# Experts' first step moved into step (16, 0) of the last attention steps

## The edit

Unit 0 begins beside step (16, 0), behind that step's own instructions, and each later unit one step sooner. Fourteen units instead of thirteen lie beside attention steps. The three units with the table's parts are 14 to 16 instead of 13 to 15, and so one unit, 17, instead of two lies between them and unit 18, the first that needs the second table. The waits of GpSimd that hang on unit numbers move with them, and two waits are added for banks that attention still holds.

```diff
             for p, r in LAST_STEPS:
-                beside = p * STEPS + r > PAIRS * STEPS and r < 6 + 8 * (p == PAIRS)
-                if beside:
+                beside = p >= PAIRS and r < 6 + 8 * (p == PAIRS)
+                if beside and q > 0:
                     ahead(q, q % NBUF, q // NBUF)
                 step(p, p % 2, r)
+                if beside and q == 0:
+                    ahead(q, q % NBUF, q // NBUF)
                 if beside:
                     blocks(q)
                     q += 1
...
             def last_rows(p, r):
-                unit = (p - PAIRS) * STEPS + r - 1
+                unit = (p - PAIRS) * STEPS + r
...
                     wait(pe, "up_ok", q - 2)
+                    if q == 1:
+                        pe.wait_ge(s["exp_ok"], PAIRS * STEPS)
...
                     wait(pe, "z_ok", 2 * v if v <= TWO else 2 * v - 2)
+                    if v == 0:
+                        pe.wait_ge(s["o_ok"], PAIRS * STEPS)
```

## What the kernel has to compute

```python
# _layernorm: (x - mean) / sqrt(var + 1e-5) over the last axis
x = x + xattn(layernorm(x), ctx_1024, W_qkv, W_out, b_out)    # x, ctx: (32, 128, 128)
x = x + moe(layernorm(x), Wg, bg, Wgu, bgu, Wd, bd)
# xattn: 16 heads of 64; softmax(q k^T / 8) v, then @ W_out + b_out
# moe, for each of the 4096 tokens t:
logits = xt @ Wg.T + bg                       # 16 experts
top_vals, top_idx = top_k(logits, 2); rw = softmax(top_vals)
gu = xt @ Wgu[e] + bgu[e]; gate = min(gu[0::2], 7); up = clip(gu[1::2], -7, 7)
out_e = ((up + 1) * gate * sigmoid(1.702 * gate)) @ Wd[e] + bd[e]
out = sum over the 2 chosen experts of rw * out_e
```

## Baseline

| what | value |
|---|---|
| time, median of 3 runs | 596.41 us (596.07 to 597.79) |
| profiled execution: time, span | 595.26 us, 593.5 us |
| PE (TensorE) busy | 520.1 us, 88% |
| DVE (VectorE) busy | 521.5 us, 88% |
| ACT (ScalarE) busy | 482.1 us, 81% |
| POOL (GpSimd) busy | 465.1 us, 78% |
| `results<-z,stage`, the indirect DMAs of the experts' results on POOL | 72 of 1000 ns |

### Profiler output for the unedited kernel

One profiled execution on the slowest core, in us unless ns is written; L12 is line 12 of the kernel. 1 busy time (PEld: TensorE's weight loads), 2 busy tenths in 40 slices (PEclk: granted clock), 3 DMA queues, 4 the chain that ended last, 5 costly groups with the idle time before them and its releaser, 6 DMA issues.

```text
span 593.5 us, 20076 instructions
## 1 busy us (share of the span) xinstructions
PE 520.1 (88%) x6712; PEld 443.9 (75%) x6712; DVE 521.5 (88%) x1496; ACT 482.1 (81%) x1364; POOL 465.1 (78%) x567
## 2 busy tenths in 40 slices
PE   1898999999999999999999999999867787999800
PEld 0567899899999998989888899998756555666500
DVE  4879999999999999999999999999997879877606
ACT  0898999999999999999999999999966565766500
POOL 8995766789898988989898898988884577777730
PEclk9999999999999999999999999999989999999955
DMA  9793175229307384930762393175603232333139
GB/s 267 198 327 73 11 211 181 44 55 328 89 11 191 82 275 127 315 87 12 230 189 44 76 316 87 25 240 167 120 21 87 67 93 83 97 95 93 47 121 321
DMA packets 69703, 81.64 MB, mean 138 GB/s; under 512 B 8116, under 2 KB 47564, under 8 KB 69604
## 3 DMA queue, kind: packets, MB, share of 16 engines
q1 hardware_dynamic: 56244, 67.60, 39.9%
q0 software_dynamic: 4352, 8.47, 4.3%
q10 hardware_dynamic: 9008, 4.30, 2.7%
HBM read 18.82 MB, written 46.31 MB: 110 GB/s over the span
## 4 chain that ended last, share of the span: by engine, by line
PE 66%; DVE 15%; ACT 7%; issue 6%; DMA 3%; ACTq 2%; POOL 1%; POOLq 0%; SPq 0%; DVEq 0%
PE bank L1385 16%; PE bank L1384 16%; PE bank L1386 15%; PE bank L1502 8%; PE bank L1550 4%; PE bank L1591 3%; DMA ctx_sb<-results 2%; ACT probs L612 2%; DVE pT L1251 2%; ACTq L511 1%; DVE qmax L1230 1%; PE bank L1640 1%; PE bank L1624 1%; DVE o_nat L1286 1%; PE bank L1529 1%
## 5 line engine op out<-in xcount | busy, mean ns | idle before, releaser
L612 ACT ACTIVATE probs<-bank,nbias 128x128 f32<-128x128 f32 x512 | 146.4, 369 | 4.2
L1251 DVE TENSOR_TENSOR pT<-bank,pT 128x512 f16<-128x512 f32 x128 | 87.4, 683 | 9.2 <-ACT pT L631 6.3
L928 POOL DMA_INDIRECT results<-z,stage x72 | 72.0, 1000 | 21.8 <-issue 15.2
L1230 DVE TENSOR_REDUCE qmax<-bank 128x4 f32<-128x512 f32 x128 | 87.0, 679 | 0.6 <-PE bank L1386 0.6
L1386 PE MATMUL bank<-keys,q_pad 128*128 128x128 f16 x480 | 87.1, 220 | 0.0
L1385 PE MATMUL bank<-keys,q_pad 128*128 128x128 f16 x480 | 87.1, 220 | 0.0
L1384 PE MATMUL bank<-keys,q_pad 128*128 128x128 f16 x480 | 87.1, 220 | 0.0
L814 POOL DMA_INDIRECT places<-payload,slots x64 | 66.0, 1032 | 22.5 <-issue 9.9
L1502 PE MATMUL bank<-ident,probs 128*128 128x128 f32 x512 | 78.7, 277 | 3.7 <-DVE pT L1251 3.1
L631 ACT ACTIVATE pT<-bank 128x512 f16<-128x512 f32 x128 | 78.2, 611 | 4.3 <-PE bank L1502 3.3
L1384 PE MATMUL bank<-xT,w_qkv 128*128 128x256 f16 x256 | 69.9, 273 | 1.1 <-DVE xT L974 0.8
(11 more groups left out here) (266 smaller groups left out, 1950.4 us busy)
## 6 DMA issues: line engine op xcount, KB each, us to landing
places<-z SPq DMA_DIRECT2D x8, 4160.0 KB, 14.9
q_pad<-q_nat SPq DMA_DIRECT2D x120, 128.0 KB, 2.4
stage<-places SPq DMA_DIRECT2D x64, 65.0 KB, 2.3
ctx_sb<-results SPq DMA_DIRECT2D x14, 256.0 KB, 4.8
ctx_sb<-in_ctx_dram ACTq DMA_DIRECT2D x4, 512.0 KB, 10.7
stage<-in_L_ffn_Wgu_dram SPq DMA_DIRECT2D x1, 2048.0 KB, 9.4
out_dram<-x_sb ACTq DMA_DIRECT2D x7, 256.0 KB, 5.8
stage<-in_L_xattn_W_qkv_dram SPq DMA_DIRECT2D x3, 512.0 KB, 6.8
```

Source lines behind the costliest of these rows:

```text
L612: last = nc.scalar.activation(probs[:, b, k, :], score_bank[b][:, k * P:(k + 1) * P], ACT.Exp, bias=nbias[:, b, k:k + 1], scale=exp_scale)
L928: nc.gpsimd.indirect_dma_start(out=results, out_offset=bass.IndirectOffsetOnAxis(ap=to, axis=0), in_=z[:, (q - 5) % NZ, t, :], in_offset=None,
L1230: nc.vector.tensor_reduce(qmax[:, r % 2, :], score_bank[r % 2][:, :].rearrange("p (h k) -> p h k", h=4), AX.X, ALU.max).then_inc(s["qmax_o ...
L1251: nc.vector.tensor_tensor(pT[:, r % 2, LO, :], pt_bank[:, :], pT[:, r % 2, HI, :], ALU.subtract).then_inc(s["pt_lo"], 1)
```

## On the chip

Change in run time: +1.0%.

The kernel became slower: 602.76 us median of 8 runs against 596.31 us of 10 runs of the kernel before beside it, a ratio of 1.0101 (95% interval 1.0082 to 1.0120). The profiled execution took 603.89 us, with a span of 602.2 us.

The account below looks back on a forecast made before the run. GpSimd's unbroken queue of indirect DMAs was taken to set the end: 1.6 us gained from filled idle time, against likeliest 1.2 us of delayed slots, net about 0.4 us gained, giving 596.0 us, range 594.2 to 597.9 us.

Parts of the forecast that it names:

- GpSimd's queue bounds the kernel from 468 us on: From 468.23 to 571 us GpSimd issues indirect DMAs 0.30 us apart, about 1.27 us each, and this sets the end.
- a unit less in the tail: One experts' unit fewer at the end, some 2.4 us of TensorE, was said to save nothing by itself.
- the queue is several us behind the experts: GpSimd's queue of results runs several us behind TensorE, so holding back unit 18's load was said to stay hidden.
- the two moved sends: The first two result sends go ahead of the layernorm's statistics on GpSimd, filling idle time: 1.6 us gained.
- the wait for the second table is hidden: At unit 18, which needs that table, GpSimd's queue of results, several us behind TensorE, was said to hide a wait.
- the delay of the slots: VectorE's slots, at 462.64 us before, come behind one more experts' unit: 0.5 to 2.5 us later, likeliest 1.2 us.
- The case named for a slower kernel: Slots a whole unit and a stall later, 3.5 us; GpSimd's queue starts 1.9 us later: 598.3 us.

## Looking back

### Why the prediction was wrong

The prediction was 596.0 us in a range of 594.2 to 597.9 us; measured were 602.76 us. The main cause of the loss: GpSimd's unbroken queue of indirect DMAs, which sets the end, starts late, because the sooner units put more work in front of the attention's last steps and so delay the slots (where the rows of one of the last pairs go in the order of the experts, which VectorE works out in step (16, 5)) that the queue waits for by 7.4 us. With GpSimd alone held for 5.0 us in that queue, in the kernel before, the time grew by 4.09 us.

- That GpSimd's queue bounds the kernel from 468 us on, with 0.30 us between one indirect DMA and the next, was right. After the change the row that waits for the slots came 8.65 us later and the last send 7.85 us later. The Trainium skill's page "DMA: Bandwidth & Descriptors", section "Latency and other measured facts", puts a first byte on GpSimd's path at about 1 us and gives the work of GpSimd's own cores on each DMA as the reason. These traces agree in size, with 0.97 us for which one such DMA holds the engine; they do not time the first byte.
- That a unit less in the tail is worth nothing by itself fits the trace, and no run tests it alone: GpSimd's queue ran without a gap above 0.65 us from 478 us to its end.
- That the queue is several us behind the experts and hides what holds unit 18 back was right before the change and failed by a little after it: the lead of the experts' last scaled result over the last send fell from 6.04 to 3.37 us, TensorE waited 0.85 us for unit 18's rows, and one send waited 0.35 us longer than the usual 0.30 for its result. So in this execution the last six sends went out when the experts, 10.5 us later at their end, allowed it, 0.35 us behind the queue's own pace. Their lateness goes with the queue's: holding GpSimd alone for 5.0 us made the experts' end 3.58 us later.
- That the two moved sends fill idle time was right in kind and too large: 1.6 us were forecast; 1.28 us were gained where they were moved to, and 0.8 us were left of it at the end of the queue (106.66 us from the row that waits for the slots, instead of 107.46).
- That the wait for the second table is hidden held nearly: with that part of the change alone the kernel took 595.92 us against 595.04 us, a seventh of the loss.
- The step that failed is the delay of the slots. It was put at 0.5 to 2.5 us, likeliest 1.2 us, as the part of one unit's work that does not fit into idle time; it was 7.4 us, 2.2 us of it more work on VectorE (12.99 us instead of 10.83 up to the slots) and 5.3 us more waiting. The case named for a slower kernel, a unit and a stall of 3.5 us, was the right mechanism at half its size.

Why it was so large, the runs show in part. The first unit does not start sooner at all: its transposes stand behind step (16, 0) on TensorE as before, at 449.71 us before and 449.72 us after, less the 1.22 us by which that execution was late already. Instead step (16, 1) moved behind unit 1's transposes, their wait for `bT` (0.78 us), the load of the experts' numbers (0.99 us) and unit 0's gate and up, and VectorE had its probabilities 3.95 us later. Before the change that step's attention ran while `bT` was made. With the attention of step (16, 1) alone put first again on TensorE, the kernel took 598.66 us, a loss of 3.62 us instead of 6.45. One unit more stands in front of the slots, too: without a unit beside step (16, 4) the delay of the slots fell from 7.4 to 3.5 us, and with both undone to 1.2 us.

TensorE's clock is a smaller part. In the profiled execution the granted clock was 0.82 to 0.85 between 455 and 495 us, behind TensorE's idle times, where it had been 1.00; with dummy matmuls in idle places it was 1.00 again up to 495 us and the slots were 5.5 us late instead of 7.4. With attention put first on TensorE in all shared steps, and no dummies, it was 1.00 there, too, and the slots were 5.4 us late. The Trainium skill's page "TensorE: Matmul & The Clock Gate", Part 1, says that "the default state is throttled, and activity releases the throttle"; the traces agree, with 0.50 granted where no matmul runs, from 565 to 575 us of the kernel before.

Open stays how the rest divides. With step (16, 1) first and no unit beside step (16, 4) the kernel was still 3.35 us above before: there the layernorm's statistics came 2.4 us late and held the queue, and no run tells whether the early units' place in the queue of ScalarE, of VectorE or of TensorE did that.

### What to carry to other kernels

Follow the engine whose queue ends last back to its first unbroken instruction, and ask what releases that one; a change that starts other work sooner helps only if that release comes sooner, and it is delayed by all that the change puts in front of it in any in-order queue. A chain that runs from engine to engine passes on more than the busy shares suggest: here VectorE had 2.2 us more work up to the slots and had them 7.4 us later. Before moving work "one step sooner", look where it stands in each engine's order, since it may be at the same place on one and only push others back.

### What the runs showed of the hardware

- The changed kernel's time scattered with the granted clock: 599.96 us at a mean of 0.973, 603.09 to 604.02 us at 0.957 to 0.959, with one of 603.48 us at 0.966 out of the order. The kernel before stayed within 594.56 to 597.28 us on one chip at means of 0.964 to 0.975, with no such order in them.
- In the changed kernel TensorE stood idle for 0.99 us, marked "issue", where it first loads the experts' numbers, and for 0.58 and 0.70 us at the next two loads.
- At the lower clock (0.50 granted from 454.65 to 455.71 us) the four 128x128 float32 transposes of step (16, 1) took 1.06 us instead of 0.61.
